# A wait for each gather's landing ahead of the next one, beside two expert loops

### Which function is being tuned?

```python
# layer 0: one expert of 8 (128 -> 512 -> 128)
for e in range(NUM_EXPERTS):
    mask = (top_idx == e)[..., None].astype(x.dtype)
    h = jax.nn.relu(jnp.einsum('bsd,df->bsf', x, w1[e]) + b1[e])
    y = jnp.einsum('bsf,fd->bsd', h, w2[e]) + b2[e]
    out = out + mask * y
...
# layer 1: three experts of 16 (128 -> 256 -> 128)
hidden = jax.nn.relu(jnp.einsum('btd,edh->bteh', x, W1) + b1)
expert_out = jnp.einsum('bteh,ehd->bted', hidden, W2) + b2
return jnp.einsum('bte,bted->btd', gate_topk, expert_out)
```

### What does the change do?

Ahead of each gather but the first of a call that passes `True`, GpSimd waits until the semaphore of that batch shows all earlier gathers of the batch landed. Such calls are those of batches 0 and 1 in both layers, as far as they stand ahead of the next `power`; the others are as they were.

```diff
-            def gather(l, b, first, last):
+            def gather(l, b, first, last, beside=False):
...
                 for i in range(first, last):
                     c = i % K * T + b * W + i // K
+                    if beside and i:
+                        pool.wait_ge(s_gat[b], landed[l] - 16 * (W * K - i))
                     nc.gpsimd.indirect_dma_start(...).then_inc(s_gat[b], 16)
...
-            gather(1, 0, 0, 4)
-            gather(1, 1, 0, 4)
+            gather(1, 0, 0, 4, True)
+            gather(1, 1, 0, 4, True)
             power(8)
...
-            gather(3, 0, 0, 12)
-            gather(3, 1, 0, 8)
+            gather(3, 0, 0, 12, True)
+            gather(3, 1, 0, 8, True)
             power(16)
             gather(3, 1, 8, 12)
```

### What did one profiled run look like?

The page is one execution under the profiler, slowest core; times in us unless marked ns, Lnnn a source line. Parts: engine busy times, 40 slices in busy tenths (PEclk is TensorE's granted clock), DMA queues, the critical chain, the costliest instruction groups (busy, mean ns, idle before and its releaser), DMA issues.

```text
span 610.9 us, 9548 instructions
## 1 busy us (share of the span) xinstructions
PE 448.9 (73%) x2682; PEld 365.7 (60%) x2682; DVE 346.2 (57%) x1230; ACT 229.4 (38%) x596; POOL 212.8 (35%) x269
## 2 busy tenths in 40 slices
PE   3877772899878876931799646836969999996950
PEld 2765572698846665531599645815757676783840
DVE  3645365564567765317344223456686758867885
ACT  1111000465544641110366333514355656654420
POOL 5100165002441156766100524546621225552014
PEclk9895555899998995555899967877779999996555
DMA  7389992222192000111233433211100000000002
GB/s 207 72 311 355 383 408 104 60 64 64 53 294 91 0 28 30 53 47 39 82 107 104 121 84 100 69 44 39 32 1 1 2 0 1 2 2 1 1 2 69
DMA packets 59256, 53.82 MB, mean 88 GB/s; under 512 B 11618, under 2 KB 45491, under 8 KB 59076
## 3 DMA queue, kind: packets, MB, share of 16 engines
q1 hardware_dynamic: 52996, 43.76, 22.4%
q0 software_dynamic: 4096, 8.40, 4.9%
q10 hardware_dynamic: 2112, 1.05, 0.6%
HBM read 24.35 MB, written 28.84 MB: 87 GB/s over the span
## 4 chain that ended last, share of the span: by engine, by line
PE 47%; DVE 17%; issue 9%; ACT 8%; another core or an unknown queue 6%; DVEq 4%; POOL 4%; DMA 2%; SPq 1%; ACTq 0%; POOLq 0%
PE bank L1953 8%; PE bank L1964 7%; PE bank L1840 5%; PE bank L1856 4%; PE bank L1845 3%; ACT xn L1454 3%; PE bank L1976 2%; POOL rowbuf L535 2%; PE bank L1828 2%; ACT r L1537 1%; DVE stats L652 1%; PE bank L1871 1%; PE bank L1688 1%; DVE x L1130 1%
## 5 line engine op out<-in xcount | busy, mean ns | idle before, releaser
L535 POOL DMA_INDIRECT rowbuf<-h_sb,slots x64 | 63.0, 984 | 35.4 <-DVE slots L937 17.8
L522 POOL TENSOR_SCALAR nmr<-mv 128x4 f32<-128x4 f32 x32 | 7.8, 245 | 171.1 <-DVE veps L659 161.5
L1537 ACT ACTIVATE r<-bank,b 128x128 f32<-128x128 f32 x224 | 64.5, 380 | 4.6 <-PE bank L1964 4.0
L1964 PE MATMUL bank<-wall,r 128*128 x448 | 62.4, 286 | 2.6 <-DVE h_sb L1144 2.1
L546 POOL DMA_INDIRECT vZ<-rowbuf,slots x40 | 38.6, 966 | 71.7 <-DMA rowbuf<-h_sb 60.8
L1144 DVE TENSOR_TENSOR h_sb<-bank,b2all 128x128 f32<-128x128 f32 x88 | 22.5, 286 | 69.9 <-PE bank L1976 35.0
L1964 PEld LDWEIGHTS bank<-wall,r 128*128 128x128 f32 x448 | 57.5, 201 | 3.0 <-issue 3.0
L1856 PE MATMUL bank<-vB,eT 128*128 128x36 f32 x384 | 50.6, 281 | 1.9 <-ACT eT L1473 1.9
L1856 PEld LDWEIGHTS bank<-vB,eT 128*128 128x128 f32 x384 | 50.7, 206 | 2.0 <-ACT eT L1473 2.0
L1953 PE MATMUL bank<-on,eT 128*128 128x128 f32 x224 | 32.4, 290 | 22.7 <-ACT r L1537 17.2
L1840 PE MATMUL bank<-VW,xnT_all 128*128 128x512 f32 x64 | 40.5, 725 | 10.4 <-ACT xnT_all L1462 6.6
(11 more groups left out here) (272 smaller groups left out, 919.5 us busy)
## 6 DMA issues: line engine op xcount, KB each, us to landing
rowbuf<-zero SPq DMA_DIRECT2D x17, 1024.0 KB, 11.5
wall<-in_w SPq DMA_DIRECT2D x4, 2048.0 KB
h_sb<-rowbuf SPq DMA_DIRECT2D x88, 64.0 KB
rowbuf<-h_sb SPq DMA_DIRECT2D x88, 64.0 KB
x<-in_x ACTq DMA_DIRECT2D x4, 256.0 KB, 5.2
rowbuf<-h_sb,slots POOLq DMA_INDIRECT x64
b2all<-in_L_ffn_b SPq DMA_DIRECT2D x1, 1024.0 KB, 16.6
out<-h_sb SPq DMA_DIRECT2D x4, 256.0 KB, 2.6
```

The source lines that it names most:

```text
L535: nc.gpsimd.indirect_dma_start(rowbuf[0:MOE[l][0] * REGION * P], bass.IndirectOffsetOnAxis(slots[:, k * T + t:k * T + t + 1], 0), tile_of( ...
L1537: i = a.activation(mid_rows(l, p * R + j, c), mid_bank(l, p * R + j, c), ACT.Relu, bias=b1[l][:, bass.ds(e[j] * C + c, 1)])
L1964: i = mm(second_bank(l, s), mid_rows(l, s, c), wall[:, bass.ds(e[j] * n + (WHALF + c * P), P)], start=(c == 0), stop=(c == C - 1))
```

### How long did it take before?

| what | value |
|---|---|
| time, median of 3 runs | 614.35 us (613.02 to 614.86) |
| the profiled execution's own time, its span | 612.8 us, 610.9 us |
| TensorE busy | 448.9 us (73% of the span) |
| VectorE busy | 346.2 us (57%) |
| GpSimd busy | 212.8 us (35%) |
| gathers on GpSimd, 64 in all, by output: vZ 40, h_sb 12, wall 12 | 38.6 us busy in the 40 of vZ, 0.966 us each |
| mean granted TensorE clock | 0.80 of full |

### Faster or slower?

Slower: a run takes 1.5% more time than it did.

| what | before | after |
|---|---|---|
| median, same series of runs | 614.61 us (613.02 to 621.23, 4 runs) | 624.94 us (622.27 to 628.40, 4 runs) |
| ratio | | 1.015 (1.0098 to 1.0201) |
| profiled execution, span | 612.8 us, 610.9 us | 628.4 us, 626.6 us |
| mean granted TensorE clock | 0.80 | 0.79 |

The kernel became slower by 1.5% (1.0 to 2.0%). The profiled execution after is the longest of its four; so of its 15.7 us more of span not all belongs to the change. A ratio with an interval compares only executions within 1.5% of the fastest of their kernel, the chip's faster state, while a median counts all of them, so the two can differ.

A forecast was written before the change was run, and what follows sets the result against it. The prediction took the serial chain of gather landings in the second expert loop as the bound: 10.3 us late, less most of a 5.93 us stall, say +7, first loop about zero, giving 621.5 us, range 612 to 634.

The forecast's parts named there:

- A burst of gathers stalls the loop, and pacing takes the stalls away: Second expert loop: batch 0's twelve-gather burst costs some 12 us, a second burst costs VectorE 5.93 us; the change removes bursts.
- A gather with its landing costs about 3.0 us, and the chain of twenty then sets the loop: Second expert loop: period about 3.0 us instead of 1.25; last landing 405.2 instead of 394.9, loop 10.3 us late at round 33.
- The saved stall of the first burst is given back in round 27: Second expert loop: VectorE, some 15 us early without its stall, waits in round 27 for batch 0's gathers until about 377.
- The second loop as a whole costs 4 to 10 us, say 7: Second expert loop: 10.3 us late, less most of the 5.93 us stall after it; sum +4 to +10, say +7.
- In the first loop four and four gathers trade a 3.7 us stall against a later norm, about zero: First expert loop: a 3.73 us stall saved against a norm some 5 us later, net about zero.
- The way to the other side, a landing of under 2 us and a saved stall: Second expert loop: landing under 2 us ends the chain by about 385, saves the 12 us stall, about 606 us; faster 0.17.

### Why was the prediction right in direction and near in size?

The kernel went from 614.61 to 624.94 us, ratio 1.015 (1.0098 to 1.0201). The main cause is the chain of twenty gathers in the second expert loop, twelve of batch 0 and eight of batch 1. With a wait for the landing between them they are 3.15 us (batch 0) and 2.80 us (batch 1) apart and not 1.25 us. VectorE waits for them inside the loop, for 19.45 us in round 27 of 36, where it adds the gathered rows of batch 0, and for 16.00 us in round 33, where it adds those of batch 1. With the waits in this loop alone the median was 625.89 us beside 617.81, in four runs of which one, at 615.96, showed no loss. When the chain was broken, by waits on batch 0 alone, on batch 1 alone or ahead of every second gather, there was no loss left (ratios 1.000, 0.990 and 0.987). The prediction said 621.5 us, 612 to 634, slower.

**A burst of gathers stalls the loop, and pacing takes the stalls away.** Right. Before, VectorE stood 12.67 us and 5.93 us in the two bursts; after, its longest wait for a store was 2.85 us. With a wait ahead of every second gather of the second loop and none in the first, the kernel took 608.55 us beside 617.81 (0.9874, 0.9774 to 0.9974): the stalls cost real time, and they are gone at 2 us a gather too.

**A gather with its landing costs about 3.0 us, and the chain of twenty then sets the loop.** Right. This rested on one clean landing of 2.66 us in the trace before. The forecast had the last waiting gather issued 55.1 us after the first one and the last landing of batch 1 at 64.3 us; the trace after has 55.5 and 64.6 us. Before, that landing came at 54.1 us. By the Trainium skill, page DMA: Bandwidth & Descriptors, section "Anatomy of one DMA — SWDGE (gpsimd) path", such a DMA costs 2.0 us fixed plus a small part for its bytes, an estimate of 2.15 us for these 64 KB; the trace has 2.4 to 3.9 us from a gather's start to its landing beside the loop, and the measurement decides.

**The saved stall of the first burst is given back in round 27.** Right: round 27 came 37.3 us after the first gather and 37.2 us before. VectorE was ready for it 19.4 us sooner than before, where the prediction had some 15 us, and waited all of that away. With the waits on batch 0 alone the kernel took 618.25 us beside 617.81 (1.000, 0.9941 to 1.006).

**The second loop as a whole costs 4 to 10 us, say 7.** About right. Between the first gather and the `xn` behind the loop, which is ScalarE's normalising of the next layer's batch 1, the change added 5.9 us: 10.5 us at round 33, less the stall of 5.93 us behind it, that no longer comes, and some 1.3 us more. Of products at the lower clock level there are 1.4 us: the two groups just ahead of this `xn` took 2.07 and 1.06 us, and 1.12 and 0.60 before. With the waits in this loop alone the stretch was 8.9 us longer, in the trace of one of the long runs. The medians are 10.3 us apart, so some 4 us of the whole loss are not placed by these traces.

**In the first loop four and four gathers trade a 3.7 us stall against a later norm, about zero.** The exchange is there, the zero is not settled. The norm began 5.6 us later, and `xn` no more than 0.3 us later, both from the first gather. But with the waits there alone the ratio was 1.0085 (1.0043 to 1.0127), some 5 us of 617.8, while the medians, 618.45 and 617.81 us, are 0.64 us apart. If the 5 us are real, this term was mis-sized, and where they come from is open. Behind that `xn` its trace is 3.7 us longer up to the third batch's `xn` than the one before, but so is, in part or in full, that of a kernel in which the first loop was not touched (1.7, 3.0 and 4.2 us in three of the four kernels of that kind, nothing in the fourth). In the first loop, waits on batch 0 alone, which leave the norm nearly in place (0.6 us later), measured 1.0032 (0.9992 to 1.0073), which is too wide to say whether the norm is the cause.

**The way to the other side, a landing of under 2 us and a saved stall.** It did not come, since no landing in the second loop took under 2.4 us. But its mechanism holds: cutting the cost of a gather to about 2 us, by having two in flight, gave 608.55 us beside 617.81, 1.3% less, where the 606 us worked out for it would have been 1.4% less than the 614.35 us it started from.

The prediction laid the chain serially over both batches, and the experiments bear it out that this makes the loss. What it did not see is that one part of the change by itself is a gain: in the second loop waits on batch 0 alone changed nothing that could be measured, waits on batch 1 alone made the kernel faster by 1% (0.9903, 0.9859 to 0.9947), and only both together lose. With waits on batch 1 alone its gathers could start 23.6 us after the first one of the loop; under the full change they started at 35.9, behind batch 0.

Of the profiled execution's 15.7 us, 4.9 us lie behind the loop. In the six experiments this tail was 198.7 to 200.2 us long, before it was 199.1, after it was 203.9. In it a stretch of 16.9 us at a granted clock of 0.85 took 19.8 us at 0.74, with the same instructions. As the tail of the kernel with the second loop's waits alone was 200.1 us, this is not shown to be the change's.

### What carries over to other kernels?

A wait for the landing between transfers turns throughput into latency: count the transfers, multiply by the time from one to the next (here 2.8 to 3.2 us, nearly all of it the landing, and not the 0.95 us of the issue in the profile), and put the end of that chain against the first point where an engine in the loop needs the data. If a burst hurts what runs beside it, thin it only as far as that deadline allows: two in flight here took both the stall and half of the wait away. Pace the transfers that have slack, and look at what stands in order behind them on the same engine, the next batch's transfers above all.

### What did the runs show of the hardware?

A gather's bar on GpSimd is 0.94 to 1.15 us long in the trace before, and 0.95 to 1.01 us in the paced chain, but there its data had landed only 2.4 to 3.9 us after its start. The Trainium skill, page Perfetto Trace Analysis, section "DMA Instruction — SWDGE (GPSIMD)", says that the reported end is that of the descriptors' generation and not of the movement; these rows agree.

With twelve gathers of 64 KB issued at one per 1.25 us, tile transfers of SyncE were held up for 12 us, while the DMA engines were on average 27% busy (windows of the kernel before; us, busy of TensorE, its weight loads, VectorE, ScalarE, GpSimd, then granted clock, DMA share, GB/s):

```profile
348.20:359.50 11.30, 0.01 (x1) 0.04 (x1) 0.49 (x2) 1.57 (x7) 5.67 (x6) 0.72 0.27 70
```

So it is not the mean bandwidth: with two gathers in flight the engines were 49% busy over 26 us, at 130 GB/s, and no such wait came. The Trainium skill, page DMA: Bandwidth & Descriptors, section "Queues, rings and completion order", says that each DMA engine takes turns, packet by packet, between the queues that have work for it; by that alone one would look for a tile load to get its turns between the gathers' packets, but the loop stood for 12 us, and the trace does not show where in the path the transfers waited. At one gather per 2 us (two in flight) the longest wait for a store was 2.7 us. What holds them up was not tried.
